# A graph layer on one core: message stage in groups of 512 edges instead of 256, rows scaled in place, merged turning products, batch statistics beside the first gathers, last stage unrolled

## What was changed

The message stage takes groups of four chunks (KM = 4, 49 groups), with static indices. `u` rows and `x` rows have rings of four; the scaling by the row's deviation is done in place in the `x` row, so `msg` goes. The sums go to two buffers in the space of the zero rows, `turned` to the space of the two statistics sums, and `pturn` and `comb` have one buffer each. Turning is one product for each chunk and half, over all the columns that the chunk can reach, instead of one for each pair of chunks. Row statistics are read in pairs of rows, without the aggregate instruction. TensorE's order becomes combine g-1, spread the keys of g+1, turn g. Gathers take their indices straight from `gdst`, and the batch statistics are computed in the message block, where GpSimd's gathers do not wait for them. The last stage has static indices too. With NX = 0 all the functions named early do nothing. Scatters and gathers stay 196 each.

```diff
@@ -18,6 +18,10 @@
+NX = 0
+KM = 4
+MRING = 4
+MSEL = 3
...
-                pe.wait_ge(s2, 1)
-                for j, t in enumerate((usum, qsum)):
-                    for g in range(G):
-                        last = nc.tensor.matmul(pt[j][:, 0:D], ones[:, :], t[:, g, :], start=(g == 0), stop=(g == G - 1))
-                last.then_inc(p2, 1)
...
+        rx = [sb(f"rx{s}", [128, KM, D], f32, ph) for s in range(MRING)]
+        ru = [sb(f"ru{s}", [128, KM, D], f32, ph) for s in range(MRING)]
+        sel = [[sb(f"msel{s}_{k}", [128, (k + 1) * 128], f32, ph) for k in range(KM)] for s in range(MSEL)]
+        diag = [sb(f"mdiag{s}", [128, KM, 128], f32, ph) for s in range(2)]
+        sums = [zrows[:, s * KM * D:(s + 1) * KM * D].rearrange("p (k d) -> p k d", k=KM) for s in range(2)]
+        turned = [t[:, :, :].rearrange("p g d -> p (g d)").rearrange("p (h j) -> p h j", h=KD) for t in (usum, qsum)]
...
+        keyrow = [ps(f"mkeyrow{s}", KM * 128, ph) for s in range(2)]
+        pturn = ps("pturn", KD * KM * 128, ph)
+        comb = ps("mcomb", KM * D, ph)
+        fut = ps("fut", KD * 256, ph)
+        fwr = ps("fwr", 2 * D, ph)
...
+                def load(g):
+                    after(sp, m_pt, (g - MRING + 1) * KD)
+                    sp.dma_start(rx[g % MRING][:, :, :].rearrange("p (a k) d -> p a (k d)", k=K),
+                                 xdst[2 * g:2 * g + 2].rearrange("a p r -> p a r")).then_inc(mx_loaded[g % MRING], 16)
...
+                def preload(f):
+                    after(sp, f_ut, (NX + f - EBUF + 1) * 4)
+                    load_u(sp, NX + f, NX + f)
+                    if NX == 0:
+                        load_x(sp, f, f, xve)
...
+                def gather(g):
+                    after(pool, m_y, g - MRING + 1)
+                    pool.sem_inc(pool_passed, 1)
+                    for k in range(KM):
+                        c = g * KM + k
+                        pool.indirect_dma_start(ru[g % MRING][:, k, :], None, ubuf,
+                                                IOA(ap=gdst[:, c:c + 1], axis=0)).then_inc(mu_gathered[g % MRING], 16)
+
+                def add(g):
+                    pool.wait_ge(m_sums, g + 1)
+                    pool.wait_ge(m_target, g + 1)
+                    after(pool, m_added, g * (16 * KM))
+                    pool.sem_inc(pool_passed, 1)
+                    for k in range(KM):
+                        c = g * KM + k
+                        pool.indirect_dma_start(agg2, IOA(ap=tsrc[:, c:c + 1], axis=0), sums[g % 2][:, k, :], None,
+                                                compute_op=ALU.add).then_inc(m_added, 16)
+
+                for g in range(MRING):
+                    gather(g)
+                for g in range(NM):
+                    add(g)
+                    if g + MRING < NM:
+                        gather(g + MRING)
+                pool.wait_ge(m_added, NM * 16 * KM)
...
+                def select(g, k):
+                    c = g * KM + k
+                    if k == 0:
+                        dve.wait_ge(m_row, g + 1)
+                        after(dve, m_pt, (g - MSEL + 1) * KD)
+                    chosen = select_chunk(k, ksrc[:, c:c + 1], keyrow[g % 2], sel[g % MSEL][k], scnt[:, c:c + 1])
+                    if k == KM - 1:
+                        chosen.then_inc(m_sel, 1)
+
+                def rows(g):
+
+                    slot, turn = g % MRING, g // MRING + 1
+                    dve.wait_ge(mu_gathered[slot], turn * (16 * KM))
+                    nc.vector.tensor_tensor(ru[slot][:, :, :], ru[slot][:, :, :], sc, ALU.mult).then_inc(m_a, 1)
+                    if g:
+                        choose(g)
+                    dve.wait_ge(m_a, g + 1)
+                    nc.vector.tensor_tensor(ru[slot][:, :, :], ru[slot][:, :, :], bi, ALU.add).then_inc(m_b, 1)
+                    if g:
+                        aim(g)
+                    dve.wait_ge(m_b, g + 1)
+                    dve.wait_ge(mx_loaded[slot], turn * 16)
+                    nc.vector.scalar_tensor_tensor(out=rx[slot][:, :, :], in0=ru[slot][:, :, :], scalar=0.0, in1=rx[slot][:, :, :],
+                                                   op0=ALU.max, op1=ALU.add).then_inc(m_y, 1)
+                    dve.wait_ge(m_y, g + 1)
+                    for q in range(KM // 2):
+                        last = nc.vector.bn_stats(stat[:, g % 2, q, :], rx[slot][:, 2 * q:2 * q + 2, :].rearrange("p k d -> p d k"))
+                    last.then_inc(m_s, 1)
...
+                for k in range(KM):
+                    select(0, k)
+                choose(0)
+                aim(0)
+                for g in range(NM + 3):
+                    small = scales(g) if g < NM else []
+                    late = early_inverse((g - 3) // 2) if g >= 3 and g % 2 and (g - 3) // 2 < NX else []
+                    if g < NM:
+                        rows(g)
+                    early_y(2 * g - 1)
+                    if small:
+                        small.pop(0)()
+                    early_stats(2 * g - 1)
+                    if small:
+                        small.pop(0)()
+                    for k in range(KM):
+                        if g + 1 < NM:
+                            select(g + 1, k)
...
                         if small:
                             small.pop(0)()
...
+                def message(g):
 
                     act.wait_ge(m_rstd, g + 1)
-                    after(act, m_pt, g - ERING + 1)
-                    for k in range(K):
-                        last = nc.scalar.activation(msg[slot][:, k, :], rx[slot][:, k, :], ACT.Identity,
-                                                    bias=mrs[:, 2, k:k + 1], scale=mrs[:, 1, k:k + 1])
+                    for k in reversed(range(KM)):
+                        last = nc.scalar.activation(rx[g % MRING][:, k, :], rx[g % MRING][:, k, :], ACT.Identity,
+                                                    bias=mrs[:, g % 2, 2, k:k + 1], scale=mrs[:, g % 2, 0, k:k + 1])
                     last.then_inc(m_msg, 1)
 
-                def turn(g, slot):
-                    act.wait_ge(m_pt, g + 1)
-                    after(act, m_comb, g - 1)
-                    nc.scalar.copy(turned[slot % 2][:, :, :],
-                                   pturn[slot % 2][:, :].rearrange("p (h j) -> p h j", h=KD)).then_inc(m_turned, 1)
-
-                def evacuate(g, slot, use):
+                def turn(g):
+                    for h in range(KD):
+                        act.wait_ge(m_pt, g * KD + h + 1)
+                        after(act, m_comb, g - 1)
+                        nc.scalar.copy(turned[g % 2][:, h, :], pturn[:, h * 512:(h + 1) * 512]).then_inc(m_turned, 1)
+
+                def evacuate(g):
                     act.wait_ge(m_comb, g + 1)
-                    after(act, m_added, (g - ERING + 1) * (16 * K))
-                    nc.scalar.copy(sums[slot][:, :, :], comb[slot % 2][:, :].rearrange("p (k d) -> p k d", k=K)).then_inc(m_sums, 1)
-
-                def step(g, slot, use, more=True):
-                    turn(g - 2, (slot - 2) % ERING)
-                    message(g - 1, (slot - 1) % ERING)
-                    deviation(g)
-                    if more:
-                        spread(g + 2, slot)
-                    evacuate(g - 3, *back(slot, use, 3))
-                for g in range(3):
-                    spread(g, g)
-                deviation(0)
-                message(0, 0)
-                deviation(1)
-                spread(3, 3)
-                turn(0, 0)
-                message(1, 1)
-                deviation(2)
-                spread(4, 4)
-                over(act, 3, NG - 2, ERING, step)
-                for g in (NG - 2, NG - 1):
-                    step(g, g % ERING, g // ERING, False)
-                turn(NG - 2, NG - 2)
-                message(NG - 1, (NG - 1) % ERING)
-                evacuate(NG - 3, (NG - 3) % ERING, (NG - 3) // ERING)
-                turn(NG - 1, NG - 1)
-                for g in (NG - 2, NG - 1):
-                    evacuate(g, g % ERING, g // ERING)
+                    after(act, m_added, (g - 1) * (16 * KM))
+                    nc.scalar.copy(sums[g % 2][:, :, :], comb[:, :].rearrange("p (k d) -> p k d", k=KM)).then_inc(m_sums, 1)
...
+                for g in range(2):
+                    spread(g)
+                act.wait_ge(s2, 16)
+                for g in range(NM + 5):
+                    if 0 <= g - 1 < NM:
+                        turn(g - 1)
+                    if g < NM:
+                        deviation(g)
+                    early_relu(2 * g)
+                    if 0 <= g - 1 < NM:
+                        evacuate(g - 1)
+                    spread(g + 2)
+                    if g < NM:
+                        message(g)
...
+                for j, t in enumerate((usum, qsum)):
+                    for g in range(G):
```

(254 more changed lines are left out.)

452 lines of the change are left out of this document (201 added, 251 removed).

## The computation

```python
def _L0_gnn_ref(h, edge_index, W1, b1, g1, bt1, W2, b2, g2, bt2, eps_gin):
    src, dst = (edge_index[0], edge_index[1])
    agg = jax.ops.segment_sum(h[src], dst, num_segments=N)
    z = (1.0 + eps_gin) * h + agg
    t = jnp.dot(z, W1) + b1
    t = jax.nn.relu(_batchnorm(t, g1, bt1))
    conv_out = jnp.dot(t, W2) + b2
    out = jax.nn.relu(_batchnorm(conv_out + h, g2, bt2))
    return out
def _L1_gnn_ref(x, W, edge_row, edge_col, edge_val):
    support = jnp.einsum('nd,od->no', x.astype(jnp.float32), W.astype(jnp.float32))
    gathered = edge_val.astype(jnp.float32)[:, None] * support[edge_col]
    out = jax.ops.segment_sum(gathered, edge_row, num_segments=N)
    return out
x = _layernorm(x + _L0_gnn_ref(x, stack([src, dst]), ...), axis=-1)
x = _layernorm(x + _L1_gnn_ref(x, L1_gnn_W, src, dst, edge_weight), axis=-1)
```

## Where the time went without the edit

| | |
|---|---|
| time, median of 3 runs | 5390.59 us (5389.84 to 5393.84) |
| the profiled execution: its own time, its span | 5394.05 us, 5392.4 us |
| busy over the span | PE 4017.2, DVE 3813.5, ACT 3023.6, POOL 2561.7 us |
| message stage, 3617 to 4316 us | 699 us: PE busy 460, DVE 411, ACT 286, POOL 531; granted TensorE clock 0.80, DMA share 0.59 |
| last stage, 4316 to 5392 us | 1076 us: PE busy 594, DVE 1006, ACT 1041, POOL 52; granted clock 0.70, DMA share 0.94 |

### Profiler output for the unedited kernel

How to read it: one execution, slowest core, us unless ns; L and a number is a source line. 1 busy time by engine, 2 the same in 40 slices (tenths; PEclk the granted TensorE clock), 3 DMA queues, 4 the chain that set the end, 5 groups by cost and what they waited for, 6 DMA issues and landing times. The chain is left out here.

```text
span 5392.4 us, 86631 instructions
## 1 busy us (share of the span) xinstructions
PE 4017.2 (74%) x26830; PEld 2983.3 (55%) x26830; DVE 3813.5 (71%) x6389; ACT 3023.6 (56%) x5247; POOL 2561.7 (48%) x1586
## 2 busy tenths in 40 slices
PE   8133327887999999999999999976776555555553
PEld 6122224444677777777777777755665454555553
DVE  4111108998677777777777777766665489999998
ACT  1000003443566666666666666644443389999999
POOL 7167770000566666666666666658877600000000
PEclk9666669999999999999999999988778767677776
DMA  9955559997455555555555555545566579999997
GB/s 397 426 131 86 85 75 368 410 410 303 172 210 210 210 208 208 208 208 208 208 209 209 209 208 208 207 172 114 116 127 153 114 307 395 396 394 395 396 394 270
DMA packets 342604, 1312.22 MB, mean 243 GB/s; under 512 B 46066, under 2 KB 98034, under 8 KB 267194
## 3 DMA queue, kind: packets, MB, share of 16 engines
q1 hardware_dynamic: 198358, 873.99, 42.6%
q0 software_dynamic: 98752, 230.92, 18.1%
q10 hardware_dynamic: 45428, 206.53, 9.4%
HBM read 821.77 MB, written 489.49 MB: 243 GB/s over the span
## 5 line engine op out<-in xcount | busy, mean ns | idle before, releaser
L792 DVE TENSOR_TENSOR tl<-tf,th 128x512 f16<-128x512 f32 (+1 forms) x784 | 1054.9, 1401 | 266.7 <-ACT th L745 266.7
L863 POOL TENSOR_TENSOR usum<-usum,ub 128x1024 f32<-128x1024 f32 x196 | 643.9, 3285 | 667.8 <-DVE ub L805 667.7
L705 PE MATMUL pc<-w2h,th 128*128 128x256 f16 x3136 | 855.4, 273 | 1.4 <-DVE ub L805 1.4
L707 PE MATMUL pc<-w2h,tl 128*128 128x256 f16 x3136 | 855.4, 273 | 0.0
L706 PE MATMUL pc<-w2l,th 128*128 128x256 f16 x3136 | 855.3, 273 | 0.0
L757 ACT ACTIVATE sq<-ub 128x1024 f32<-128x1024 f32 x196 | 207.2, 1057 | 779.0 <-DVE ub L805 779.0
L1265 PE MATMUL wr<-ident,wt 128*128 128x128 f32 x1568 | 317.6, 369 | 437.8 <-ACT wt L1289 437.8
L742 ACT ACTIVATE tf<-pt,bias,scale 128x512 f32<-128x512 f32 (+1 forms) x784 | 612.1, 781 | 9.5 <-PE pt L695 9.5
L745 ACT ACTIVATE th<-pt,bias,scale 128x512 f16<-128x512 f32 (+1 forms) x784 | 616.1, 786 | 0.0
L396 PE MATMUL comb<-rows_x,sel 128*128 128x256 f32 x980 | 269.9, 440 | 456.1 <-DMA rows_x<-in_x,gsrc 300.3
L866 POOL TENSOR_TENSOR qsum<-qsum,sq 128x1024 f32<-128x1024 f32 x196 | 548.9, 2800 | 0.0
(11 more groups left out here) (181 smaller groups left out, 9732.8 us busy)
## 6 DMA issues: line engine op xcount, KB each, us to landing
agg<-zrows SPq DMA_DIRECT2D x198, 1024.0 KB, 9.7
xb<-in_x SPq DMA_DIRECT2D x195, 512.0 KB, 9.5
ab<-agg SPq DMA_DIRECT2D x195, 512.0 KB, 8.8
xc<-in_x SPq DMA_DIRECT2D x195, 512.0 KB, 4.6
ac<-agg SPq DMA_DIRECT2D x195, 512.0 KB, 5.6
ubuf<-ub ACTq DMA_DIRECT2D x195, 512.0 KB, 4.7
un<-ubuf SPq DMA_DIRECT2D x97, 1024.0 KB, 9.1
xn<-in_x SPq DMA_DIRECT2D x97, 1024.0 KB, 7.3
```

What stands on the lines that cost most here:

```text
L705: nc.tensor.matmul(o, th[s][:, k, c], w2h[:, k, :], start=(k == 0), stop=False)
L707: last = nc.tensor.matmul(o, tl[s][:, k, c], w2h[:, k, :], start=False, stop=(k == KH - 1))
L792: nc.vector.tensor_tensor(tl[s][:, m, 0:n], tf[:, m, 0:n], th[s][:, m, 0:n], ALU.subtract).then_inc(tl_ready, 1)
L863: nc.gpsimd.tensor_tensor(usum[0:P], usum[0:P], ub[s][0:P], ALU.add).then_inc(usum_done, 1)
```

## Measured

Change in run time: +2.7%.

| | before | after |
|---|---|---|
| time, median | 5392.22 us (5389.84 to 5394.71) | 5536.46 us (5533.69 to 5537.46) |
| span of the profiled execution | 5392.4 us | 5532.0 us |

The change makes the kernel slower: the ratio is 1.0267, 95% interval 1.0249 to 1.0284. The runs before are those of the table further up and one more. The medians are 144.2 us apart, the two profiled executions 139.6.

The account below looks back on a forecast made before the run. A loop through all engines was to bound the message stage: 14.6 us plus 2.4 for the lower clock, 17.0 per 512 edges, above GpSimd's 13.5. 134 us more, less 3 at the start, gave 5522 us, range 5430 to 5600.

Parts of the forecast that it names:

- The floor stays GpSimd's 13.5 us: Message stage: four scatters (1646 ns), four gathers (1128 ns), each with about 0.3 us before it, need 13.5 us per 512 edges.
- The loop, term by term: Message stage: one loop through every engine per 512 edges, turn to hand-overs, sums to 14.6 us, above GpSimd's 13.5.
- The 4.5: Message stage, TensorE: the new turn's 2560 columns take about 4.5 us, from 1.50 us for 768 columns in two passes.
- The lower clock costs 2.4 us per loop: Message stage: TensorE idles about 5 us per loop; a lower clock for each loop's first 5 us costs 2.4 more.
- the 17.0 us: Message stage: length of one loop per 512 edges, the 14.6 us sum plus 2.4 for the lower clock.
- Three microseconds gained where the stage begins: Message stage's start: gathering beside the statistics, where GpSimd was idle 16.21 us, fills a pipeline early; counted as 3 us.
- The last stage unrolled at no price: Last stage: same bytes moved, DMA full and ScalarE busy; unrolling priced at nothing.
- Merged turning products priced at nothing beyond their columns: Message stage, TensorE: the new turn priced by its 2560 columns, about 4.5 us, with no separate term for merging.
- The loop was to cost 134 us: Message stage: 49 loops of 17.0 us make 833 us against 699, 134 more.

## Afterwards

### Why the prediction was right on the message stage and wrong on its start

The forecast was 5522 us (5430 to 5600) against 5391, and 5536.46 us were measured. The change made the kernel 2.7% slower. The main cause is that the new order joins TensorE, ScalarE and VectorE in one loop per 512 edges, in which each works while the others wait: TensorE turns the rows, ScalarE copies the turned half, TensorE combines (multiplies by the weights) and spreads the next keys, VectorE makes the selections, ScalarE scales the next rows. It takes 17.06 us, of which 2.75 come from TensorE's lower clock; before, 14.3 us went by for 512 edges, at the pace of GpSimd's scatters and gathers. Reordering alone took the loss away: with the next keys spread before the combining, and the rows scaled before the sums are copied out, the same instructions took 5395.22 us, 0.9994 of the kernel before.

**The floor stays GpSimd's 13.5 us, four scatters and four gathers: confirmed, a little low.** With the loop shortened by both reorderings, the stage ran at 13.87 us per 512 edges, and from 3700 to 4200 us GpSimd never waited for another engine. The prediction took 1646 and 1128 ns for a scatter and a gather; there they took 1895 and 976. In the kernel before, 512 edges took 13.5 to 13.9 us in most of the stage; its mean of 14.3 has waits of about 4 us for the landing of scatters in it, and the stage's start.

**The loop, term by term: confirmed.** The prediction said 4.5 for the turn at the full clock, 0.6 for the copy, 3.6 for combining, 0.9 for the keys, 2.4 for the selections, 2.1 for scaling and 0.5 for hand-overs, 14.6 us in all. With TensorE's idle time filled by four products that nothing reads, which held its clock at 1.00, the loop took 14.32 us, and the turn 4.55. In the changed kernel the others are 0.64, 3.56, 1.06, 2.30 and 2.17, hand-overs included. The 4.5 does not follow from the row it was taken from: 1.50 us for 768 columns, scaled to 2560, are 5.0; that it was met is not a merit of the sum. That an engine's order of instructions counts follows from the waits: the selections of group g+1 waited 3.9 us for keys that stood behind the combining of g-1 on TensorE, 29 times in 500 us. The Trainium skill says in "Trainium Architecture — The Big Picture", section "Inside one NeuronCore", that each engine has an instruction stream of its own and that they synchronize only through semaphores; the trace agrees, as in that wait of 3.9 us.

**The lower clock costs 2.4 us per loop: confirmed, a little small.** It cost 2.75, and 135 us in all; the kernel with the filled idle time took 5408.90 us, 1.0018 of the kernel before. The turn took 7.30 us after 4.52 us of idleness and 4.55 after 1.09 with the filler; the granted clock of the stretch was 0.80 and 1.00, where 1.00 is the upper of the two levels, 1.2 and 2.4 GHz, throughout. The loop without this term was predicted 0.3 us too long and the term 0.35 too short, so that the 17.0 us come close to the measured 17.06 partly because the two misses cancel. The Trainium skill describes such a thing in "TensorE: Matmul & The Clock Gate", section "HAM oscillation — how this bites in real kernels": a wait in each turn of a loop makes the clock fall, so that each turn starts slow. There the wait is for a DMA, here it is for VectorE and ScalarE, and the trace agrees, as filling the wait ends it.

**Three microseconds gained where the stage begins: wrong, in sign and size.** The prediction read the 16.21 us that GpSimd was idle ahead of its first gather as time in which it could gather once the batch statistics were moved out of its way, and put the moved statistics themselves at nothing. From the last sum of the dense block to the first scatter the kernel now takes 56.5 us instead of 42.2, 14.3 more, and 56.9 to 59.4 in four variants of the changed kernel (one or both reorderings, the turning products not merged, the idle time filled). The gathers still begin 15.10 us after the last sum, because the dense block does not end before SyncE's last stores of zeros have landed, seven of 1 MB at 10.4 us each at the median. Before, the statistics ran under those stores, at the end of the dense block; in the message block they stand behind them: VectorE's first instruction on them came 5.3 us after GpSimd's last sum before, and 20.7 after, 15.4 later. That the first group is twice as long cost nothing beside it: from the end of VectorE's last step on the statistics to the first scatter were 27.5 us before and 26.4 after, so the later statistics are the whole loss. The statistics did not hold the dense block open for long either: SyncE's first load behind it came 13.8 us after the issue of the last store before, and 13.0 after. That the stores hold the block up is read from the two timelines; no run moved them.

**The last stage unrolled at no price: confirmed.** It took 1071.4 us against 1069.8.

**Merged turning products priced at nothing beyond their columns: confirmed.** Unmerged, the turn took the same 7.30 us and the kernel 1.0260 of the time before, against 1.0267.

**How the sum came out.** The loop was to cost 134 us and cost 132 between the first scatter and the last; the start was to save 3 and lost 14; the dense block ended 6 us earlier, which is a spread between executions, as it ended 2.7 us earlier to 1.1 us later than before in those four variants, which share it. The start alone is 17 us off; with the smaller misses of the loop the time came out 14 us above the forecast, well inside the range.

The two causes overlap: filling the gap alone saved 134 us and reordering alone 148, each about the whole loss. Either brings the loop close to GpSimd's pace of 13.9 us, so that little should be left for the other; the two together were not run. With both reorderings the stage itself, from the first scatter to the last, took 682.0 us against 689.4 before, but the start kept its loss, 59.4 against 42.2. So groups of 512 edges in a better order only came level with groups of 256.

### What to carry to other kernels

When a pipelined stage is regrouped, write down for each engine which group it serves between two waits, and follow the loop through them until it comes back: if its length exceeds the busiest engine's time, the order sets the pace. A larger group lengthens each term of it: the turn here grew from 768 columns for 256 edges to 2560 for 512. Price TensorE's products in such a loop from rows that follow an idle time like the loop's, not from back-to-back ones. Before moving a tail of work into the next block "beside" something, look at what ends the block that it leaves.

### What the runs showed of the hardware that was not expected

A scatter took longer on GpSimd when VectorE worked on large tiles beside it. The four scatters of one group in the changed kernel, from the timeline, with VectorE's operations on 128x1024 elements beside the second and third; the second and third of the next group, with the same operations beside them but no gathers left; and the first two of four near the end of the stage, when VectorE has nothing to do, while ScalarE scales rows and TensorE turns them beside the scatters as before (the other two took 1.55 us as well):

```profile
4399.02 1.62 POOL L994 DMA_INDIRECT agg<-zrows,tsrc  x1 [3.76 <-ACT zrows L1219]
4400.94 1.92 POOL L994 DMA_INDIRECT agg<-zrows,tsrc  x1 [0.30 <-issue]
4403.16 2.18 POOL L994 DMA_INDIRECT agg<-zrows,tsrc  x1 [0.30 <-issue]
4405.65 1.55 POOL L994 DMA_INDIRECT agg<-zrows,tsrc  x1 [0.30 <-issue]
...
4417.89 2.00 POOL L994 DMA_INDIRECT agg<-zrows,tsrc  x1 [0.30 <-issue]
4420.20 2.22 POOL L994 DMA_INDIRECT agg<-zrows,tsrc  x1 [0.31 <-issue]
...
4433.10 1.55 POOL L994 DMA_INDIRECT agg<-zrows,tsrc  x1 [8.83 <-ACT zrows L1219]
4434.96 1.55 POOL L994 DMA_INDIRECT agg<-zrows,tsrc  x1 [0.31 <-issue]
```

With both orders changed the mean over 3700 to 4200 us rose from 1822 to 1895 ns, 0.3 us for four. That is about what separates the 13.87 us per 512 edges from the 13.6 that were expected, though waits for landings and short last groups go into that mean too. That VectorE's work is the cause is read from what runs side by side; no run altered it.
